# Causal attention turned round: queries on partitions, one exponential, probabilities turned by TensorE

## The chip, the core and the metric

The program runs on one core of a Trainium2 chip. Its engines work side by side and wait for each other on semaphores: TensorE (PE: matmuls, with its weight loads as PEld), VectorE (DVE), ScalarE (ACT), GpSimd (POOL) and SyncE (SP, which issues the DMAs). Every engine executes its own list of instructions strictly in order, so an instruction that waits also holds up all that stand behind it. The metric is the device time of one launch in microseconds, lower is better.

## What is computed

A block of attention with 16 heads of 64, over 4 batches of 1024 tokens, followed by a gated residual, two layers of windowed attention, and MLPs. Only the first part is touched:

```python
q, k, v = jnp.einsum('bsx,xAnh->Abnsh', input, w)        # b=4, s=1024, x=128, n=16, h=64
q = q + q_bias[:, None, :]
a = jnp.einsum('bnqh,bnkh->bnqk', q, k) * h ** (-0.5)
...
a = a + relative_causal(pos_scores)                      # a term of the distance q - k
mask = jnp.tril(jnp.ones((s, s), dtype=bool))
a = jax.nn.softmax(jnp.where(mask, a, NEG_INF), axis=-1)
o = jnp.einsum('bnqk,bnkh->bqnh', a, v).reshape(b, s, n * h)
out = o @ (out_kernel * (fan_in * fan_out) ** (-0.25)) + out_bias
```

The position term is folded into the product of q and k: a head's q and k have 64 rows of their own and further rows of sines and cosines. Precision is kept by splitting each factor into a rounded high part and a low remainder (`qh`, `ql` and so on, fp32r), and by adding three products: high by high, high by low, low by high.

## The kernel before

`add_attention` (L378) works through 64 heads (4 batches of 16), two heads to a pair, four heads to an iteration of the loop. A head's causal score matrix is 8 by 8 tiles of 128, of which the lower 36 are needed.

Keys lie on the partitions. `STEPS` has 12 steps (NS) for a head: a block of 128 keys by up to 512 queries. At each step PE makes the scores `st` of the next step with three matmuls and, on the diagonal, a bf16 mask (`scores`, L574 to L585); ACT takes the exponential twice, as `p32` and as rounded `ph` (`exp`, L707, L709); DVE, or POOL for four of the steps, subtracts them to the remainder `pl` (`low_part`, L789, L849); and PE adds three matmuls into `po` (`outputs`, L597 to L600). `vh` and `vl` carry a block of ones between the two heads' values, so that the sum of the probabilities comes out in the same matmul.

Since keys lie on partitions, a query's maximum cannot be had from `st`. So PE computes the scores of the next head a second time, with queries on partitions and from the high parts alone, in 12 pieces with 8 masks (`max_piece`, L556 to L566); DVE reduces each (L773), PE turns the 8 columns of maxima (`turn_max`, L572), and a DMA writes them, negated, as row 96 of `qh`, where they meet a row of ones in `kh`. This spares the exponential a bias.

Between the steps stand the projections of the next pair, 10 uses of one bank `g0` (`PROJ`, placed by `PROJ_AT`; L528 to L530, turns of v in L548), and the products with `wo` in `g1` (L607). DVE and ACT take them (L686 to L799), POOL adds and splits the queries (L858, L864) and multiplies by the reciprocal of the sum (`normalise`, L871). The order on every engine is the order of these Python loops: `PROJ_AT`, `QH_AT`, `MAX_AT`, `BY_POOL`, `SUM_AT` and the rest say at which step each piece stands.

Of the kernel before, what the change touches and what calls it, by code (L numbers as in the profile page):

```python
# [5 lines left out]
F32 = mybir.dt.float32  # L6
F32R = mybir.dt.float32r
# [6 lines left out]
P = 128  # L14
# [43 lines left out]
def add_mod_and_weights(nc, m, i, scratch):  # L58

    with ExitStack() as ctx:  # L60
# [15 lines left out]
        masks = sb("masks32", [P, 4 * P])  # L76
# [58 lines left out]
        def _(dve):  # L135
# [161 lines left out]


def allocate_attention(nc, ctx):
# [4 lines left out]
    a.vh = [sb(f"vh{p}", [P, TILES, 3, DH], F32R) for p in range(2)]  # L304
    a.vl = [sb(f"vl{p}", [P, TILES, 3, DH], F32R) for p in range(2)]
    a.ph = sb("ph", [P, 3, CH], F32R)
    a.pl = sb("pl", [P, 3, CH], F32R)
    a.ou = [sb(f"ou{e}", [P, S]) for e in range(2)]
# [4 lines left out]
    a.gate = sb("gate", [P, B])  # L313
    a.gate_bias = sb("gate_bias", [P, B])
    return a


def prepare_attention(m, i):
# [3 lines left out]
    def work(nc, ctx, sem):  # L322
        tables_in, high, settled, gates = sem("tables_in"), sem("position_high"), sem("settled"), sem("gates")
        T = slice(DH, DH + FREQS)
        tk = a.ou[0]

        def sync(sp):
            sp.dma_start(tk[T, :], i["tk"]).then_inc(tables_in, 16)
            sp.dma_start(a.qa[:, :], i["qa"]).then_inc(tables_in, 16)

        def between(act, n):

            h = n - 2
            if h == 0:
                act.wait_ge(tables_in, 32)
# [3 lines left out]
        def gpsimd(pool):  # L339
            for h in range(SLOT):  # L340
                ones = pool.memset(a.kh[h][96:97, :].bitcast(F32), 1.0)

            ones.then_inc(settled, 1)
            pool.wait_ge(settled, 1)
            for p in range(2):
                pool.memset(a.vh[p][:, :, 1, :].bitcast(F32), 1.0)
                pool.memset(a.vl[p][:, :, 1, :].bitcast(F32), 0.0)
            for v in (a.vh[1], a.vl[1]):
                pool.memset(v[:, TILES - 1, 0:3:2, :].bitcast(F32), 0.0)
            pool.memset(a.ph[:, (NS - 1) % 3, :].bitcast(F32), 0.0)  # L350
            pool.memset(a.pl[:, (NS - 1) % 3, :].bitcast(F32), 0.0)
            pool.memset(a.ot[:, :], 0.0)
            pool.memset(a.rb[:, :], 0.0)
            pool.memset(a.ou[1][:, :], 0.0)
            pool.memset(a.den[:, 1, :], 1.0).then_inc(settled, 1)
            pool.wait_ge(settled, 2)

            pool.wait_ge(tables_in, 32)
# [4 lines left out]
            pool.wait_ge(settled, 3)  # L363
# [14 lines left out]
def add_attention(nc, m, i, scratch, dinv):  # L378

    ITERS = PAIRS // 2 * B
    PREP = 10  # L390
    with ExitStack() as ctx:
# [4 lines left out]

        a = m.att
        kh, kl, vh, vl, ph, pl, ou, den, rb, ot, qa, gate = (
            a.kh, a.kl, a.vh, a.vl, a.ph, a.pl, a.ou, a.den, a.rb, a.ot, a.qa, a.gate)
        qh = [sb(f"qh{h}", [P, S], F32R) for h in range(SLOT)]  # L400
        ql = [sb(f"ql{h}", [P, S], F32R) for h in range(SLOT)]
# [3 lines left out]
        qt = sb("qt", [P, 2, CH])  # L405
        vt = sb("vt", [P, S])
        p32 = sb("p32", [P, 3, CH])
        mxp = sb("mxp", [P, 2, NPC])
        mrow = sb("mrow", [TILES, 2, P], F32R)
        rcp = sb("rcp", [P, 2, TILES])  # L410
        st = [ps(f"st{k}") for k in range(2)]
        sm = [ps(f"sm{k}") for k in range(2)]
        po = [ps(f"po{k}") for k in range(2)]
        g0, g1 = ps("g0"), ps("g1")

# [3 lines left out]
        g0_ready = sem("g0_ready")  # L419
        g0_by_dve, g0_by_act = sem("g0_by_dve"), sem("g0_by_act")  # L420
        g1_ready, g1_read = sem("g1_ready"), sem("g1_read")
        qt_ready, qf_ready = sem("qt_ready"), sem("qf_ready")
        qsum_ready = sem("qsum_ready")
        qh_ready, ql_ready = sem("qh_ready"), sem("ql_ready")
        kh_ready, kl_ready = sem("kh_ready"), sem("kl_ready")
        sm_ready, mx_done = sem("sm_ready"), sem("mx_done")
        mx_ready, mrow_in = sem("mx_ready"), sem("mrow_in")
        st_ready, pt_ready, pv_done = sem("st_ready"), sem("pt_ready"), sem("pv_done")
        pl_by_dve, pl_by_pool = sem("pl_by_dve"), sem("pl_by_pool")
        vh_ready, vl_ready = sem("vh_ready"), sem("vl_ready")  # L430
        ou_ready = sem("ou_ready")
        den_in, rcp_ready, dinv_out, rb_in = sem("den_in"), sem("rcp_ready"), sem("dinv_out"), sem("rb_in")
        ot_ready = sem("ot_ready")

        PROJ = [("q", 0, 0), ("q", 0, 1), ("k", 0, 0), ("k", 0, 1), ("q", 1, 0), ("q", 1, 1),
                ("v", 0, 0), ("v", 0, 1), ("vt", 0, 0), ("vt", 0, 1)]
# [5 lines left out]
        LATE_PIECES = []
        BY_DVE = [s for s in range(NS) if s not in BY_POOL]
        MAX_AT = [0, 0, 1, 1, 2, 3, 4, 4, 6, 6, 7, 7]
        MROW_AT, RCP_AT, OUT_AT = 8, 4, (4, 6)

        def pieces_at(s):  # L450
            return [p for p in range(NPC) if MAX_AT[p] == s]

        SUM_AT, NORM_AT = (2, 3), 9

        def low_parts(n, s):

            if s in BY_POOL:
                return pl_by_pool, len(BY_POOL) * n + BY_POOL.index(s) + 1
            return pl_by_dve, len(BY_DVE) * n + BY_DVE.index(s) + 4

        def at(places, e, s):
            return [n for n in range(len(places)) if places[n] == (e, s)]

        def cols(c, j):
            return slice(_half(c, j), CH)

        block = ctx.enter_context(nc.Block())

        @block.sync
        def _(sp):  # L470
# [15 lines left out]
            def reciprocals(n, e):  # L486

                row = 64 * (1 - e)

                sp.wait_ge(ou_ready, 2 * n + 4)  # L490
                sp.dma_start(den[:, e, :], ou[e][row:row + 1, :].rearrange("a (p t) -> a p t", t=TILES))\
                  .then_inc(den_in, 16)
                sp.wait_ge(rcp_ready, n + 2)
                sp.dma_start(dinv[e].rearrange("(p t) -> p t", t=TILES), rcp[:, e, :]).then_inc(dinv_out, 16)
                sp.wait_ge(dinv_out, 16 * (n + 1))
                sp.dma_start(rb[64 * e:64 * e + 64, :], dinv[e:e + 1].broadcast_to([64, S])).then_inc(rb_in, 16)

            def send_max(slot, par, use):

                sp.wait_ge(g1_read, use)  # L500
# [1135 lines left out]
```

## Time and profile before

| | us |
|---|---|
| median of 3 runs (2586.04 to 2589.44) | 2587.59 |
| the profiled execution's own time | 2586.31 |
| its span, first to last instruction | 2584.5 |
| set-up, first layer norm | 0 to 82.8 |
| attention | 82.8 to 1568.6 |
| the rest | 1568.6 to 2584.5 |

Engine totals over the span are PE 2298.2 us busy, DVE 2006.8, ACT 1633.3 and POOL 1213.9. They are averages over stages. In the rows further down, a timeline row gives start, duration, engine, line, operation, and output and input; neighbours of one kind may be joined with a count (x2). Matmuls overlap in the array, so what one costs is the distance from its start to the next start, and not its duration. The same holds to a lesser degree for ACT and DVE.

### The profile page before, as it was taken

Reading aid. Unit: us, or ns where it says so; the run is one execution under the profiler, and the core shown is the slowest. Engines: PE = TensorE matmul, PEld = TensorE weight load, DVE = VectorE, ACT = ScalarE, POOL = GpSimd, SP = SyncE. Lnnn points to the kernel's source line nnn. Section 1 sums busy time; section 2 is a strip of 40 time slices with the busy share of each in tenths; the row PEclk is TensorE's granted clock in tenths of the full one; section 3 lists DMA queues with packets and bytes.
Section 4 is the critical chain, followed back from the end, with each engine's and each line's share of the span. In section 5 each row is a group of like instructions: output and inputs, shape, how many; then the busy total and the mean of one; then the engine's idle time right before and its main releaser. Section 6 shows DMA issues by size and latency. Waiting matters only on the chain. (4 is left out here: it accounts for less than half of the span.)

```text
span 2584.5 us, 50243 instructions
## 1 busy us (share of the span) xinstructions
PE 2298.2 (89%) x14809; PEld 1737.5 (67%) x14875; DVE 2006.8 (78%) x3295; ACT 1633.3 (63%) x3896; POOL 1213.9 (47%) x903
## 2 busy tenths in 40 slices
PE   5599999999999999999999994788888878988877
PEld 2277777777777777777777771566665456766634
DVE  4488888888888888888888885787776567787755
ACT  2266666666666666666666661688886348888832
POOL 2255555555555555555555553344443124444410
PEclk9599999999999999999999996899999889899979
DMA  4000000000000000000000002011110001011100
GB/s 158 27 19 23 19 30 23 30 23 30 23 30 22 31 22 20 29 23 30 23 30 23 30 23 90 21 26 26 26 24 20 0 13 29 21 28 24 24 5 32
DMA packets 53093, 74.18 MB, mean 29 GB/s; under 512 B 24426, under 2 KB 31516, under 8 KB 52484
## 3 DMA queue, kind: packets, MB, share of 16 engines
q1 hardware_dynamic: 53060, 73.78, 9.7%
q8 instruction: 16, 0.26, 0.0%
q14 instruction: 17, 0.14, 0.0%
HBM read 48.32 MB, written 6.55 MB: 21 GB/s over the span
## 5 line engine op out<-in xcount | busy, mean ns | idle before, releaser
L707 ACT ACTIVATE p<-st 128x512 f32<-128x512 f32 (+3 forms) x769 | 377.1, 490 | 469.5 <-PE st L585 383.1
L773 DVE TENSOR_REDUCE mxp<-sm 128x1 f32<-128x512 f32 (+3 forms) x780 | 405.0, 550 | 120.2 <-PE sm L566 98.3
L849 POOL TENSOR_TENSOR pl<-p,ph 128x512 fp32r<-128x512 f32 (+1 forms) x256 | 294.2, 1149 | 348.3 <-ACT ph L709 326.3
L789 DVE TENSOR_TENSOR pl<-p,ph 128x512 fp32r<-128x512 f32 (+3 forms) x512 | 420.6, 838 | 18.1 <-ACT ph L709 15.9
L709 ACT ACTIVATE ph<-st 128x512 fp32r<-128x512 f32 (+3 forms) x769 | 373.4, 486 | 0.0
L1361 POOL TENSOR_TENSOR pb_l<-pb_l,rs_l 128x512 f32<-128x512 f32 x128 | 158.8, 1240 | 369.1 <-DVE rs_l L1309 369.1
L597 PE MATMUL po<-ph,vh 128*128 128x512 f32 (+3 forms) x769 | 312.2, 406 | 0.0
L600 PE MATMUL po<-pl,vh 128*128 128x512 f32 (+3 forms) x769 | 273.5, 356 | 9.7 <-DVE pl L789 9.7
L864 POOL TENSOR_TENSOR ql<-qf,qh 96x512 fp32r<-96x512 f32 x132 | 183.3, 1389 | 206.0 <-ACT qh L698 206.0
L563 PE MATMUL sm<-kh,qh 96*128 96x512 f32 (+3 forms) x780 | 271.9, 399 | 1.1 <-DVE mxp L773 1.1
L581 PE MATMUL st<-qh,kh 97*128 97x512 f32 (+3 forms) x769 | 267.9, 348 | 2.9 <-DMA qh<-mrow 2.9
L582 PE MATMUL st<-ql,kh 96*128 96x512 f32 (+3 forms) x769 | 268.6, 349 | 0.0
L583 PE MATMUL st<-qh,kl 96*128 96x512 f32 (+3 forms) x769 | 266.9, 347 | 0.0
L598 PE MATMUL po<-ph,vl 128*128 128x512 f32 (+3 forms) x769 | 265.1, 345 | 0.0
L1191 ACT ACTIVATE pb_l<-s_ps_l,nm_l,r_l 128x128 f32<-128x128 f32 x512 | 226.9, 459 | 0.0
L858 POOL TENSOR_TENSOR qf<-qf,qt 32x512 f32<-32x512 f32 x132 | 180.7, 1369 | 98.1 <-DVE qf L756 83.7
L600 PEld LDWEIGHTS po<-pl,vh 128*128 128x128 f32 x769 | 145.2, 189 | 48.4 <-DVE pl L789 30.1
L598 PEld LDWEIGHTS po<-ph,vl 128*128 128x128 f32 x769 | 146.3, 190 | 32.6 <-issue 15.3
L597 PEld LDWEIGHTS po<-ph,vh 128*128 128x128 f32 x769 | 147.9, 192 | 29.4 <-issue 15.3
L871 POOL TENSOR_TENSOR ot<-ou,rb 64x1024 f32<-64x1024 f32 x65 | 155.1, 2386 | 21.8 <-POOL pl L849 11.1
L563 PEld LDWEIGHTS sm<-kh,qh 96*128 96x128 f32 x780 | 154.2, 199 | 15.6 <-DVE mxp L773 3.7
L1092 PE MATMUL s_ps_l<-kT_l,qT_l 64*64 64x128 f32 x2112 | 151.0, 284 | 14.1 <-issue 10.8
(186 smaller groups left out, 5568.8 us busy)
## 6 DMA issues: line engine op xcount, KB each, us to landing
vs_l<-v_l SPq DMA_DIRECT2D x140, 128.0 KB, 2.3
wts<-split_weights SPq DMA_DIRECT2D x34, 512.0 KB, 3.4
rb<-denominators SPq DMA_DIRECT2D x64, 256.0 KB, 3.4
split_weights<-whl SPq DMA_DIRECT2D x2, 2048.0 KB, 7.0
wo<-in_wo_dram SPq DMA_DIRECT2D x34, 64.0 KB, 1.7
X<-in_xT_dram SPq DMA_DIRECT2D x1, 2048.0 KB
tab_of<-in_rot_dram SPq DMA_DIRECT2D x2, 1024.0 KB
out_dram<-X SPq DMA_DIRECT2D x4, 512.0 KB
```

Source lines behind the costliest of these rows:

```text
L563: mm = pe.matmul(out[:, 0:w], qh[slot][0:96, P * t:P * t + P], kh[slot][0:96, k0:k0 + w], start=True, stop=not diag)
L581: pe.matmul(out[:, 0:w], kh[slot][0:97, k], qh[slot][0:97, x], start=True, stop=False)
L582: pe.matmul(out[:, 0:w], kh[slot][0:96, k], ql[slot][0:96, x], start=False, stop=False)
L583: mm = pe.matmul(out[:, 0:w], kl[slot][0:96, k], qh[slot][0:96, x], start=False, stop=j < 4 * c)
L597: pe.matmul(out, hi, ph[:, s % 3, 0:w], start=(j == 0), stop=False)
L598: pe.matmul(out, lo, ph[:, s % 3, 0:w], start=False, stop=False)
L600: pe.matmul(out, hi, pl[:, s % 3, 0:w], start=False, stop=(j == 4 * c + 3)).then_inc(pv_done, 1)
L707: act.activation(p32[:, s % 3, 0:w], st[s % 2][:, 0:w], ACT.Exp)
L709: act.activation(ph[:, s % 3, 0:w], st[s % 2][:, 0:w], ACT.Exp).then_inc(pt_ready, 1)
L773: dve.tensor_reduce(mxp[:, par, p:p + 1], sm[p % 2][:, 0:PIECES[p][2]], AX.X, ALU.max).then_inc(mx_done, 1)
L789: dve.tensor_tensor(pl[:, s % 3, 0:w], p32[:, s % 3, 0:w], ph[:, s % 3, 0:w].bitcast(F32), ALU.subtract)\
L849: pool.tensor_tensor(pl[:, s % 3, 0:w], p32[:, s % 3, 0:w], ph[:, s % 3, 0:w].bitcast(F32), ALU.subtract)\
```

## The change

The score matrix is now made once, with queries on partitions.

- **Units.** `PAIRED` has 4 units for a head; each handles one large query tile (7, 8, 5 or 6 blocks of 128 keys wide, PSUM tile `scA`) and one small (1 to 4 blocks, `scB`). PE makes three products over each, and adds the mask as a fp32r matmul (`identr` by `nat`).
- **Maximum and exponential.** DVE takes the row maximum straight from `scA` or `scB` (`nm`, 8 reductions a head). ACT takes one exponential for each tile with `nm` as bias, and has the row sum accumulated into `den`. The 12 maximum pieces, the turn of the maxima, `mrow` and its DMA, `den`'s DMA, the second exponential and the blocks of ones are gone.
- **Turns.** Outputs need keys on partitions, so PE turns the 36 blocks of `p32` in 10 loads of up to four, alternating between the banks `turned0` and `turned1`. ACT copies each load to `ph` (rounded) and DVE subtracts for `pl`, straight from PSUM, in 12 parts a head. Load l waits for DVE to have finished load l-2.
- **Outputs.** `v` holds the high and low parts of one head side by side, 128 columns of weights. One matmul gives high and low sums in the two halves of `po`; per head 20 + 20 matmuls, in two groups that stand after the scores of units 0 and 2. ACT copies the halves to `oh` and `ol`, and POOL adds them.
- **Projections** stand in groups in units 1 and 3 and alternate between the banks `g00` and `g01` with the `wo` products: `SEQUENCE`, `EARLY`, `LATE`. POOL makes both parts of q (4 operations a head), DVE's separate q sum is gone, and DVE makes all low parts of the probabilities.

```diff
+PAIRED = [(6, 0), (7, 1), (4, 2), (5, 3)]
+PARTS = [(0, 0, 6, 0, 4, 0), (0, 1, 6, 4, 7, 0), (0, 1, 0, 0, 1, 3), (1, 2, 7, 0, 4, 0), ...
+    SEQUENCE = [("q", 1), ("q", 0), ("v", 0), ("vt", 0), ("k", 0), ("k", 1),
+                ("o", 0), ("q", 1), ("q", 0), ("v", 1), ("vt", 1), ("o", 1)]
+    EARLY = {(0, 1): [0], (0, 3): [3], (1, 1): [6], (1, 3): [10]}
+    LATE = {(0, 1): [1, 2], (0, 3): [4, 5], (1, 1): [7, 8, 9], (1, 3): [11]}
...
+            def scores(u, s, qs, ks):
+                t = PAIRED[u][s]
+                rows = slice(P * t, P * t + P)
+                for k0 in range(0, P * (t + 1), CH):
+                    k = slice(k0, min(k0 + CH, P * (t + 1)))
+                    mm = three(sc[s][:, k], qh[qs][:, rows], ql[qs][:, rows], kh[ks][:, k], kl[ks][:, k],
+                               k.stop < rows.stop)
+                mm = pe.matmul(sc[s][:, rows], m.identr[:, :], m.nat[:, :], start=False, stop=True)
+                mm.then_inc(sc_ready[s], 1)
...
+            def turn(n, l):
+                ...
+                    pe.wait_ge(pl_ready, NPARTS * n + NPARTS + parts(l - 2)[-1] + 1)
...
+                        elif k == 2:
+                            pe.wait_ge(qf_ready, 4 * g + 3)
+                            pe.wait_ge(w_in[1 - q], 16 * it + 16 + 16 * q)
+                            use(0, "v", 0, 0, 1 - q, (it + q) & 3)
...
+                            for s in range(2):
+                                pe.wait_ge(exp_done[s], NP4 * n + u + 1)
+                                if u < NP4 - 1:
+                                    scores(u + 1, s, e, 2 * q + e)
...
+                            if u == 0:
+                                pe.wait_ge(pl_ready, NPARTS * n + NPARTS)
+                                pe.wait_ge(out_taken, 2 * n + 1)
+                                outputs((2, 4), 1 - e, q if e == 1 else 1 - q)
+                            for l in loads(u)[:2]:
+                                turn(n, l)
+                            for k in EARLY.get((e, u), []):
+                                g0_use(k)
+                            for l in loads(u)[2:]:
+                                turn(n, l)
+                            for k in LATE.get((e, u), []):
+                                g0_use(k)
...
+                act.activation(p32[s][u % 2][:, 0:w], sc[s][:, 0:w], ACT.Exp, bias=nm[:, s, u % 2:u % 2 + 1],
+                               accum_out=den[:, e, t:t + 1]).then_inc(exp_done[s], 1)
...
+                            for l in loads(u - 1):
+                                high_parts(n, l)
+                            if u == 1:
+                                take_out(2 * n + 1, slice(1, 3), 1 - e)
```

On PE, before, in the second and third steps of a head: scores, a maximum piece, a projection and outputs follow each other closely, each group of three short.

```order
L581 MATMUL st0<-qh0,kh0 128x256
L582 MATMUL st0<-ql0,kh0 128x256
L583 MATMUL st0<-qh0,kl0 128x256
L585 MATMUL st0<-masks,identb 128x128
L560 REGISTER_ALU
L563 MATMUL sm0<-kh1,qh1 128x384
L566 MATMUL sm0<-masks,identb 128x128
```

On PE, now, in unit 1 of the first head of a pair, after the scores of unit 2 (`REGISTER_ALU` and `ISA` rows are where the semaphore values are made):

```order
L511 REGISTER_ALU
L516 MATMUL turned0<-ident,p32A1 128x128 x4
L511 REGISTER_ALU
L516 MATMUL turned1<-ident,p32A1 128x128 x4
L558 REGISTER_ALU
L476 REGISTER_ALU
L476 ISA
L476 MATMUL g00<-HH,wts0 128x512
L477 REGISTER_ALU
L477 MATMUL g00<-HL,wts0 128x512
L478 MATMUL g00<-HH,wts0 128x512
L511 REGISTER_ALU
```

Behind these stand a load into `turned0` again, the projection into `g01`, and one more into `g00`. So each bank is filled, and wanted back within the same unit.

On DVE, now, in the same unit: remainders and maxima alternate, and the query (L733) is taken from `g00` only after them.

```order
L756 TENSOR_REDUCE nm<-scA 128x1
L765 REGISTER_ALU
L769 TENSOR_TENSOR plA<-turned0,phA 128x4x128
L756 TENSOR_REDUCE nm<-scB 128x1
L765 REGISTER_ALU
L769 TENSOR_TENSOR plA<-turned1,phA 128x4x128
```

The next DVE row that computes is the taking of `g00` as `qf`. Before, DVE took a projection right after the step in which PE had made it.

## Rows read from the trace of the kernel before

**Rows 1.** Busy time by window, steady attention: window, length, busy us, PEclk, DMA, GB/s.

```profile
200.00:600.00 400.00, 393.04 (x2144) 310.43 (x2144) 341.38 (x559) 261.75 (x577) 225.13 (x162) 1.00 0.08 26
```

**Rows 2.** POOL's final multiply, once a head: the tile's summary, then its 64th row.

```profile
L871 POOL TENSOR_TENSOR ot<-ou,rb x65: 2338/2387/2397, 148.2 to 1560.3; 64x1024 f32<-64x1024 f32 x65
...
1547.20 2.39 POOL L871 TENSOR_TENSOR ot<-ou,rb 64x1024 f32<-64x1024 f32 x1 [0.17 <-POOL pl L849]
```

**Rows 3.** PE timeline, steady attention: start us, duration us, line, matmul, width.

```profile
804.73 0.28 PE L600 MATMUL po<-pl,vh 128*128 128x256 f32 x1
804.85 0.39 PE L581 MATMUL st<-qh,kh 97*128 97x512 f32 x1
805.09 0.40 PE L582 MATMUL st<-ql,kh 96*128 96x512 f32 x1
...
816.03 0.28 PE L582 MATMUL st<-ql,kh 96*128 96x128 f32 x1
816.14 0.28 PE L583 MATMUL st<-qh,kl 96*128 96x128 f32 x1
...
817.20 0.44 PE L600 MATMUL po<-pl,vh 128*128 128x384 f32 x1 [0.29 <-DVE pl L789]
817.48 0.40 PE L581 MATMUL st<-qh,kh 97*128 97x512 f32 x1
...
827.96 1.02 PE L607 MATMUL g<-ot,wo 128*128 128x512 f32 x2
...
835.36 0.61 PE L548 MATMUL g<-ident,vt 128*128 128x128 f32 x4
835.72 0.48 PE L597 MATMUL po<-ph,vh 128*128 128x512 f32 x1
```

**Rows 4.** DVE groups by shape, 400 to 1600: busy us, mean ns, idle before.

```profile
L773 DVE TENSOR_REDUCE mxp<-sm 128x1 f32<-128x512 f32 x312 | 208.1, 681 | 17.1 <-PE sm L563 17.1
L768 DVE TENSOR_TENSOR vl<-g,vh 128x512 fp32r<-128x512 f32 x52 | 35.7, 686 | 12.0 <-ACT vh L691 12.0
L773 DVE TENSOR_REDUCE mxp<-sm 128x1 f32<-128x128 f32 x103 | 29.4, 285 | 33.1 <-PE sm L566 33.1
```

**Rows 5.** DVE timeline: two reductions of 512 columns in a row.

```profile
807.43 1.28 DVE L773 TENSOR_REDUCE mxp<-sm 128x1 f32<-128x512 f32 x2
```

**Rows 6.** ACT timeline, attention and, last two, local attention with bias and accumulator.

```profile
803.85 0.60 ACT L707 ACTIVATE p<-st 128x512 f32<-128x512 f32 x1 [1.07 <-PE st L583]
804.34 0.59 ACT L709 ACTIVATE ph<-st 128x512 fp32r<-128x512 f32 x1
...
816.71 0.28 ACT L707 ACTIVATE p<-st 128x128 f32<-128x128 f32 x1
816.88 0.27 ACT L709 ACTIVATE ph<-st 128x128 fp32r<-128x128 f32 x1
...
1804.57 0.45 ACT L1191 ACTIVATE pb_l<-s_ps_l,nm_l,r_l 128x128 f32<-128x128 f32 x1
...
1805.01 0.46 ACT L1191 ACTIVATE pb_l<-s_ps_l,nm_l,r_l 128x128 f32<-128x128 f32 x1
```

**Rows 7.** POOL's group for the low part of q, by shape.

```profile
L864 POOL TENSOR_TENSOR ql<-qf,qh 96x512 fp32r<-96x512 f32 x104 | 144.4, 1388 | 164.4 <-ACT qh L698 164.4
```

**Rows 8.** PE at the start and the end of attention.

```profile
82.76 0.80 PE L528 MATMUL g<-HH,wts 128*128 128x512 f32 x1 [11.27 <-DMA wts<-split_weights]
...
127.71 0.52 PE L581 MATMUL st<-qh,kh 97*128 97x384 f32 x1
...
1551.86 0.27 PE L600 MATMUL po<-pl,vh 128*128 128x128 f32 x1
...
1567.80 0.75 DVE L799 SCALAR_TENSOR_TENSOR X<-g,gate,X 128x512 f32<-128x512 f32 x1 [2.17 <-PE g L676]
```

**Rows 9.** The page: granted TensorE clock in tenths, by fortieths of the span.

```profile
PEclk9599999999999999999999996899999889899979
```

**Rows 10.** Busy time by window, local attention: columns as in rows 1.

```profile
1740.00:1780.00 40.00, 34.34 (x366) 27.30 (x368) 31.15 (x57) 34.02 (x101) 17.89 (x15) 0.96 0.12 26
```

More of the change, by code:

```diff
@@ L417, in add_attention @@
+        turned = [ps(f"turned{k}") for k in range(2)]
+        po = ps("po")
+        g0 = [ps(f"g0{k}") for k in range(2)]
         w_in = [sem("wA_in"), sem("wB_in")]
         wo_in = [sem("woA_in"), sem("woB_in")]
[L419 to L424, printed above, removed]
+        g0_ready, v_taken, added = sem("g0_ready"), sem("v_taken"), sem("added")
@@ L445, in add_attention @@
[L445 to L459, printed above, removed]
@@ new lines, in add_attention, with loads, parts, half_block @@
+        rcp_ready, dinv_out, rb_in = sem("rcp_ready"), sem("dinv_out"), sem("rb_in")
+        summed, ot_ready = sem("ot_summed"), sem("ot_ready")
+        block = ctx.enter_context(nc.Block())
+        def loads(u):
+            return sorted({l for w, l, *_ in PARTS if w == u})
+        def parts(l):
+            return [k for k in range(NPARTS) if PARTS[k][1] == l]
+        def half_block(buf, t, j0, j1):
+            half = P * (t % 2)
+            return buf[0 if t >= 4 else 1][:, j0:j1, half:half + P]
@@ new lines, in outputs @@
+            def outputs(tiles, e, q):
+                for x, t in enumerate(tiles):
+                    b = 0 if t >= 4 else 1
+                    for j in range(t + 2):
+                        cols = slice(0 if j <= t else P, 2 * P)
+                        to = slice(2 * P * x + cols.start, 2 * P * x + cols.stop)
+                        w = v[q][:, j, e, :, :].rearrange("p a d -> p (a d)")
+                        pe.matmul(po[:, to], w, ph[b][:, j, cols], start=(j == 0), stop=False)
+                        mm = pe.matmul(po[:, to], w, pl[b][:, j, cols], start=False, stop=(j == t + 1))
+                mm.then_inc(pv_done, 1)
@@ L678, in _, with take @@
+            outputs((2, 4), 1, 1)
+            pe.wait_ge(wo_in[1], 16 * ITERS + 16)
+            pe.wait_ge(ot_ready, HEADS + 3)
+            pe.wait_ge(vl_ready, 4 * ITERS + 2)
+            use(0, "o", 0, 0, 1, 0)
+            pe.wait_ge(added, 4 * ITERS + 1)
+            use(1, "o", 1, 0, 1, 0)
         @block.scalar
         def _(act):
-            def project(n, p, before):
-                what, e, c = PROJ[n]
+            def take(k, count, what, c, p):
                 x = slice(CH * c, CH * c + CH)
-                act.wait_ge(g0_ready, PREP * before + n + 1)
+                src = g0[k % 2]
+                act.wait_ge(g0_ready, count + 1)
@@ new lines, in next_exp, with high_parts @@
+            def next_exp(n, u, s, e):
+                if u < NP4 - 1:
+                    exp(n, u + 1, s, e)
+                else:
+                    exp(n + 1, 0, s, 1 - e)
+            def high_parts(n, l):
+                act.wait_ge(pt_ready, NLOADS * n + l + 1)
+                for k in parts(l):
+                    _, _, t, j0, j1, at = PARTS[k]
+                    src = turned[l % 2][:, P * at:P * (at + j1 - j0)].rearrange("p (j w) -> p j w", w=P)
+                    act.activation(half_block(ph, t, j0, j1), src, ACT.Copy).then_inc(ph_ready, 1)
@@ new lines, in take_out @@
+            def take_out(count, which, e):
+                act.wait_ge(pv_done, count)
+                for rows, to in ((slice(0, DH), oh), (slice(DH, P), ol)):
+                    dst = to[DH * e:DH * e + DH, :].rearrange("p (a w) -> p a w", w=2 * P)[:, which, :]
+                    ins = act.activation(dst, po[rows, :].rearrange("p (a w) -> p a w", w=2 * P), ACT.Copy)
+                ins.then_inc(out_taken, 1)
+            for k, (what, c) in enumerate(FIRST):
+                if what != "q":
+                    take(k, k, what, c, 0)
@@ L723, in _ @@
+            for s in range(2):
+                exp(0, 0, s, 0)
             with act.Fori(0, ITERS) as it:
@@ L802, in _ @@
-            for n in range(PREP):
-                project(n, 0, 0, 0, first=True)
-            for p in range(NPC):
-                max_piece(p, 0, 0)
-            join_max(0, 0)
-            max_rows(0, 0, 0)
+            for k, (what, c) in enumerate(FIRST):
+                take(k, k, what, c, 0, 0, 0, 0, 0, 0)
+            for s in range(2):
+                maximum(0, 0, s)
             with dve.Fori(0, ITERS) as it:
```

620 lines of the change are left out of this document (269 added, 351 removed).

## The prediction, on record before the changed kernel ran

> **What bounds the kernel now.** Attention is 1485.8 us of the 2584.5, from the first projection at 82.76 to the last addition at 1567.80 + 0.75 [rows 8]; nothing after it changes. I read the busy times of a steady window first [rows 1]: PE is busy 393 us of 400 at full clock, DVE 341, ACT 262, POOL 225. PE's list of matmuls is the bound, and PE hardly waits. The reader should see next what a head costs: POOL's last multiply comes once a head, first at 148.2 and the 64th time at 1547.2 [rows 2], so a head takes (1547.2 - 148.2)/63 = **22.2 us**. The loop starts near 127.7 and ends at 1551.9 [rows 8].
>
> **What a PE instruction costs** is the distance between starts [rows 3]: 0.235 us for 512 columns (804.85 to 805.09), 0.12 for 256, 0.115 for 128 (816.03 to 816.14), and by interpolation 0.18 for 384. So 128 columns cost as much as 256. Four fp32 turns take 0.36 until the next group starts, three distances, so a turn is also 0.12. A `wo` product is two instructions of 1.02 us together, of which 0.16 overlaps with what follows: 0.9. Where PE waited for DVE, the first matmul after it took 0.28 to the next start in place of 0.18 (817.20 to 817.48): each stall costs 0.1 on top.
>
> The Trainium skill, "TensorE: Matmul & The Clock Gate", section "Back-to-back issue gap", gives 134 cycles (56 ns) between isolated matmuls of 128 columns and about 81 ns with a weight load between. By the 56 ns the 36 turns and 8 masks of a head would cost about 2.6 us less than by the rows. Here each has its own weights and the rows measure 0.115, so the row decides.
>
> **PE's work after**, per head:
> - Scores. Tiles 6, 7, 4, 5 (7, 8, 5, 6 blocks): 3 x (0.235 + 0.18), 3 x 0.47, 3 x (0.235 + 0.115), 3 x (0.235 + 0.12). Tiles 0 to 3: 3 x 0.115, 0.12, 0.18, 0.235. Sum 6.65. Eight fp32r masks at 0.115: 0.9. Together 7.6.
> - Turns: 36 x 0.115 = 4.1.
> - Outputs: 40 matmuls of 256 columns or 128, 40 x 0.117 = 4.7. This is what the change saves: the outputs were 3 x 2.2 = 6.65, and the maxima with their 8 masks are gone (2.2 + 1.0).
> - Projections are as before: (24 x 0.235 + 8 x 0.115 + 2 x 0.9)/2 = 4.2.
>
> Sum **20.6 us**, 1.6 less than the 22.2 of now. If PE never waited, the kernel would gain some 100 us in the loop.
>
> **The other engines' work.** DVE [rows 4, 5]: 681 ns at 512 columns and 285 at 128 is 0.132 for each further block. Two reductions in a row end after 1.28, so the second starts 0.60 after the first, 0.08 less than a duration. 8 maxima over 36 blocks: 8 x 0.07 + 36 x 0.132 = 5.3. 12 remainders (nearest row: `vl` from PSUM, 686 ns): 12 x 0.08 + 4.75 = 5.7. Taking two q, half of two `wo` products, four k halves and two v turns a pair: about 4.1. Together 15.2, less than the 18.9 of now (341 us in 18.0 heads). ACT [rows 6]: 0.49 between starts at 512 columns and 0.17 at 128, 0.107 per block. With bias and accumulator a 128-column exponential takes 0.44 to the next start, 0.27 more. That row has a scale from memory too, so the surcharge lies between 0 and 0.27; I take the row. 8 exponentials 6.5, 12 rounded copies 4.6, 4 half copies of `po` 2.4, projections 2.2: 15.7. POOL [rows 7]: 4 x 1.39 + 2 x 2.39 = 10.3. Nobody but PE is full. **So the question is the waits.**
>
> **The walk.** Since `scA` and `scB` exist once each and `turned` twice, every unit hands work PE to DVE to ACT to PE to ACT to DVE to PE. I laid out one pair of heads from the distances above, with 0.05 us from DVE or ACT to a waiting engine and 0.2 (DVE) or 0.28 (ACT) from the end of a matmul's distance to its reader (my estimates: the duration is 0.16 longer than the distance [rows 3], plus 0.05 to 0.1). Time 0 is PE's start on unit 0's list in the first head:
>
> - Unit 0: scores of tiles 7 and 1 to 1.98, outputs to 4.3, loads 0 and 1 to 5.2. DVE has both maxima by 3.3, ACT both exponentials by 4.8, before PE wants them: the 2.3 us of outputs hide them. No stall.
> - Unit 1: scores to 7.05, loads 2 and 3 to 7.97, q to 8.67. Then load 4 needs load 2's remainder: ACT's copy starts at 7.8, DVE's subtraction ends 9.1. **Stall 0.5.** q0 to 10.1; v wants bank `g00`, which DVE empties only after two remainders and two maxima, at 10.9. **Stall 0.8.** v to 11.6.
> - Unit 2: scores to 13.6, outputs to 15.9, loads 5 and 6 to 16.8. POOL has both parts of q ready at 16.7 (four operations of 1.3 with 0.2 between, from 10.9): no stall, but with 1.39 each one of 0.3.
> - Unit 3: scores of the next head to 18.65, loads 7 and 8, turn of v to 19.8. Load 9 needs load 7's remainder, done at 20.7 (DVE has a maximum of 1.0 in between). **Stall 0.95.** k0 to 21.9. k1 wants bank `g01`, so the turned v must pass ACT (behind an exponential of 1.1) and DVE, at 22.55. **Stall 0.7.** k1 to 23.3.
> - Second head: DVE still subtracts four k halves until 2.9 after its start, so unit 0's exponentials come 0.15 late. Unit 1: loads 3 and 4 wait 0.2; q0 in `g00` waits 0.8 for the `wo` product to be added, v in `g01` 0.3 for q. Unit 3: load 9 waits 0.95.
>
> The pair takes 46.6 us, of which 41.1 is work. Eight stalls add 0.1 each, POOL 0.3: 47.7, **23.9 us a head**, 1.7 more than now. These stalls do not average out, since each hangs on the order of the lists.
>
> **Start and end.** Ten projections in one bank, 12 maximum pieces and a DMA take 82.8 to 127.7 before the loop. After: two q, two k, then v and turns through two banks at half clock (0.43 for 512 columns) until about 95.4, scores of unit 0 to 98.9, maximum and exponential to 100.6: 27 us sooner. The clock reads 5 tenths in the second fortieth and 9 from the third [rows 9], so the loop's first piece ran at half clock before; after, a loop starting earlier and with gaps will, I estimate, be at half clock for 17 us and lose 8.5. After the loop: outputs 2.5, copies 1.3, sum and multiply 5.2, two products at half clock 4.6: 13.6.
>
> **Sum.** 100.6 + 8.5 + 64 x 23.9 + 13.6 = 1652, against 1568.6: +84. Span 2668, execution 2670 (1.8 more than the span, as before), and the median was 1.3 above the profiled execution: **2671 us**. Break-even is 22.6 us a head: only if stalls are 2 us a head instead of 3.3 is nothing lost.
>
> **Rivals.**
> 1. Shorter waits: the exponential's surcharge is near 0 rather than 0.27, restarts cost nothing, DVE and ACT start sooner after a matmul. For it: all intervals under 0.3 us here are estimates. Against it: most of the stalls lie behind DVE durations that rows give. Half of the stalls gone is 22.3 a head, 2568 us; **faster or even**.
> 2. PE stays the bound as now, 20.9 a head with a few waits like those of now: 2478 us. This needs ACT and DVE to run ahead, which lists of this order and one bank for each scores tile hardly allow. Against it: the distances of 128 columns and the waits above.
> 3. More waits or clock: with PE working 86% of the time the granted clock may sag. In local attention a window with PE busy 34.3 of 40 has 0.96 [rows 10], and the page reads 9 for most of that stretch [rows 9], so some hundredths: 0.04 x 20.6 = 0.8 a head, +50 us, 2720. If POOL's split of q is late, each head waits for it at unit 3: every 0.1 us more than 1.39 for an operation is 0.4 a head, 26 us in all. Both together pass 2740. The nearest row for POOL is the 1.39, the far bound the 2.39 of the same number of elements on 64 partitions.
> 4. The change doesn't do what it says (the loads do not overlap at all): outside the walk, over 2800.
>
> **Chances.** Walk as laid out (2619 to 2715): 0.50. Rival 1: 0.22, most of it below 2582. Rival 2: 0.09. Rival 3: 0.16. Rival 4: 0.03. The range that holds 8 of 10 goes from 2550 to 2750. Beyond 0.2% (5 us, about what can be told from no change): faster 0.24, within 0.03, slower 0.73. The few times between the walk and rival 1 make "same" small.
>
> **What would show it.** Right: 23 to 24.6 us between two of POOL's last multiplies; PE idle before turns (on DVE's `pl`) in every unit 1 and 3 and before the projections (on DVE's `qf`, `vl` and `X`), some 3 us a head together, in pieces of 0.2 to 1; no idle before outputs; granted clock at least 0.96; loop start near 100. Wrong: PE idle before the scores (then the maximum and exponential are late: rival 3's kind), PE idle on POOL's `ql`, PE busy over 95% (rival 2), 128-column fp32r matmuls or turns at another distance than 0.115, an exponential of 1024 columns that takes other than 1.2 us to the next start.

## The result, and the profile after

| | before | after |
|---|---|---|
| median (range) | 2587.39 us (2586.04 to 2589.44) | 2616.27 us (2614.19 to 2623.42) |
| ratio, 95% interval | | 1.0116 [1.0095, 1.0136] |
| first projection | 82.76 | 84.17 |
| attention ends (last addition of `X`) | 1568.55 | 1594.41 |
| a head in the loop | 22.2 us | 23.02 us |

The kernel is slower, by 28.9 us where +84 was forecast. In the profiled executions attention ends 25.9 us later. The rest took 1027.3 us from there to the span's end and 1015.9 before, but this execution of after was 7 us above its median, so most of that difference is its own.

POOL's last multiply, once a head. The columns are those of [rows 2].

```profile
116.74 2.36 POOL L841 TENSOR_TENSOR ot<-oh,rb 64x1024 f32<-64x1024 f32 x1 [0.52 <-POOL oh L835]
...
1544.02 2.38 POOL L841 TENSOR_TENSOR ot<-oh,rb 64x1024 f32<-64x1024 f32 x1 [0.17 <-POOL oh L835]
```

Both are first heads of a pair, 62 heads apart: (1544.02 - 116.74)/62 = 23.02 us. The steady window, as [rows 1]:

```profile
200.00:600.00 400.00, 367.93 (x2395) 312.74 (x2394) 270.95 (x468) 268.18 (x625) 165.80 (x107) 1.00 0.11 25
```

PE went from 98% busy to 92%, DVE from 341 us to 271, ACT stayed level, POOL fell. No engine is full any more: PE's waits count now. The next view sums them over 400 to 1400, some 21.7 pairs of heads: what PE waited for, us in all, times, longest.

```profile
PE turned L516 <- DVE plA L769: 38.8, 65, 0.8
PE g L476 <- DVE qf L733: 17.7, 22, 1.0
PE g L476 <- DVE X L750: 12.8, 22, 0.6
PE g L476 <- DVE vhl L745: 9.4, 21, 0.5
```

That is 78.7 us or 3.62 a pair, in six waits. A wait's figure leaves out 0.16 us, by which a matmul's duration exceeds its distance, so a wait of about that length shows as next to nothing. The PE timeline has them one by one (from one pair):

```profile
797.85 0.44 PE L516 MATMUL turned<-ident,p32B 128*128 128x128 f32 x2 [0.28 <-DVE plA L769]
799.95 0.50 PE L476 MATMUL g<-HH,wts 128*128 x1 [0.96 <-DVE qf L733]
...
809.71 0.66 PE L516 MATMUL turned<-ident,p32B 128*128 128x128 f32 x4 [0.76 <-DVE plA L769]
811.57 0.49 PE L476 MATMUL g<-HH,wts 128*128 x1 [0.50 <-DVE vhl L745]
...
823.02 0.50 PE L476 MATMUL g<-HH,wts 128*128 x1 [0.58 <-DVE X L750]
...
833.79 0.66 PE L516 MATMUL turned<-ident,p32B 128*128 128x128 f32 x4 [0.76 <-DVE plA L769]
```

In order: load 4 and `v`'s projection in unit 1 of the first head; load 9 and k1 in its unit 3; q0 in unit 1 of the second head; load 9 in its unit 3. The wait of `v`'s projection is 0.96 here and 0.64 in the next pair, and goes on so by turns. Two more waits, in unit 1 of the second head, are found only by distances:

```profile
820.23 1.02 PE L487 MATMUL g<-ot,wo 128*128 128x512 f32 x2
821.30 0.44 PE L516 MATMUL turned<-ident,p32B 128*128 128x128 f32 x2
...
823.60 0.40 PE L478 MATMUL g<-HH,wts 128*128 x1
824.01 0.50 PE L476 MATMUL g<-HH,wts 128*128 x1
```

Load 4 starts 1.07 after the `wo` product, where x1 and x2 below have 0.86; DVE's remainder of load 2 ends at 821.25, just ahead of it. `v`'s projection starts 0.41 after the matmul before it, in place of 0.235. So these are waits of 0.21 and 0.18, in every pair. On DVE, the place of the longest wait reads like this:

```profile
797.11 0.69 DVE L769 TENSOR_TENSOR plA<-turned,phA 128x512 fp32r<-128x512 f32 x1 [0.52 <-ACT phA L673]
797.71 0.55 DVE L756 TENSOR_REDUCE nm<-scB 128x1 f32<-128x384 f32 x1
798.18 0.68 DVE L769 TENSOR_TENSOR plA<-turned,phA 128x512 fp32r<-128x512 f32 x1
798.77 0.74 DVE L733 SCALAR_TENSOR_TENSOR qf<-g,bias,qa 128x512 f32<-128x512 f32 x1
```

`g00` was full at 797.6 (its last matmul starts at 797.18). DVE comes to it at 798.77, behind a maximum and a remainder, and PE, which wants the bank at 798.8, goes on at 799.95.

The beginning and the end of attention:

```profile
86.89 0.54 PE L476 MATMUL g<-HH,wts 128*128 128x512 f32 x1
87.27 0.39 PE L477 MATMUL g<-HL,wts 128*128 128x512 f32 x1
87.50 0.40 PE L478 MATMUL g<-HH,wts 128*128 128x512 f32 x1
...
98.10 0.50 PE L476 MATMUL scA<-kh,qh 128*128 128x512 f32 x1 [1.87 <-ACT p32A L659]
...
1571.19 1.02 PE L487 MATMUL g<-ot,wo 128*128 128x512 f32 x2
```

```profile
1587.43 2.34 POOL L841 TENSOR_TENSOR ot<-oh,rb 64x1024 f32<-64x1024 f32 x1 [8.12 <-DMA rb<-denominators]
```

The distance between 512-column matmuls falls from 0.43 to 0.235 at 87.27. The loop begins at 98.10 and ends at 1572.2. After it, POOL stands for 8.12 us before the last head's multiply, waiting for a DMA.

### The profile page after: what moved, and what is told of

It is laid out like the page before. It is cut to its first block and busy times, and to the rows that moved or that the text cites. A ratio compares the mean times of both kernels' runs of the same rounds, so it can differ in the third digit from the quotient of the medians.

```text
span 2621.7 us, 48585 instructions
## 1 busy us (share of the span) xinstructions
PE 2255.0 (86%) x16021; PEld 1790.6 (68%) x16087; DVE 1788.7 (68%) x3022; ACT 1694.6 (65%) x4151; POOL 1009.4 (39%) x702
## 5 line engine op out<-in xcount | busy, mean ns | idle before, releaser
L769 DVE TENSOR_TENSOR plA<-turned,phA 128x512 fp32r<-128x512 f32 (+3 forms) x512 | 289.6, 587 | 341.5 <-ACT phA L673 336.8
L659 ACT ACTIVATE p32A<-scA,nm 128x896 f32<-128x896 f32 (+3 forms) x257 | 245.8, 956 | 250.3 <-DVE nm L756 250.3
L756 DVE TENSOR_REDUCE nm<-scA 128x1 f32<-128x896 f32 (+3 forms) x257 | 262.2, 1020 | 94.3 <-PE scA L503 88.6
L673 ACT ACTIVATE phA<-turned 128x512 fp32r<-128x512 f32 (+3 forms) x512 | 237.4, 516 | 104.2 <-PE turned L516 103.4
L516 PE MATMUL turned<-ident,p32A 128*128 128x128 f32 x1664 | 231.1, 276 | 0.0
L528 PE MATMUL po<-phA,vhl 128*128 128x256 f32 (+1 forms) x902 | 220.1, 282 | 0.0
L529 PE MATMUL po<-plA,vhl 128*128 128x256 f32 (+1 forms) x902 | 213.2, 282 | 0.0
L476 PE MATMUL scA<-kh,qh 128*128 128x512 f32 (+3 forms) x514 | 205.1, 399 | 1.9 <-ACT p32A L659 1.9
L477 PE MATMUL scA<-kl,qh 128*128 128x512 f32 (+3 forms) x514 | 184.5, 359 | 0.0
L478 PE MATMUL scA<-kh,ql 128*128 128x512 f32 (+3 forms) x514 | 183.8, 358 | 0.0
L516 PE MATMUL turned<-ident,p32B 128*128 128x128 f32 x640 | 118.9, 284 | 59.2 <-DVE plA L769 57.5
```

The costliest lines, as they stand in the source:

```text
L476: pe.matmul(out, w_hi, x_hi, start=True, stop=False)
L477: pe.matmul(out, w_hi, x_lo, start=False, stop=False)
L478: return pe.matmul(out, w_lo, x_hi, start=False, stop=stop)
L516: mm = pe.transpose(turned[l % 2][:, P * (at + j - j0):P * (at + j - j0) + P], src[:, P * j:P * j + P], m.ident[:, :])
L528: pe.matmul(po[:, to], w, ph[b][:, j, cols], start=(j == 0), stop=False)
L529: mm = pe.matmul(po[:, to], w, pl[b][:, j, cols], start=False, stop=(j == t + 1))
```

## The experiments

The theory: PE's work is as laid out in the prediction and the loss over it is waiting, made by the order in which DVE and PE take two banks. Its rival: the loss is work (turns, dearer instructions), and the waits would come back elsewhere if mended. "A head" below is the distance of POOL's last multiplies over 62 heads; "waits" are those of PE over 400 to 1400, as above. Before, on the same chips, took 2587.28 (x1 to x4), 2589.19 (x5 to x8) and 2585.95 (x9, x10). Since these differ by up to 3 us, runs of different sets are compared by the time of a head as well, 64 of which make the loop.

| kernel | us | ratio to before | a head | PE's waits, us (count) |
|---|---|---|---|---|
| after | 2616.27 | 1.0116 | 23.02 | 78.7 (130) |
| x1 a quarter of the remainders | 2555.99 | 0.9867 [0.9848, 0.9886] | 22.10 | 50.3 (112) |
| x2 turns twice | 2791.53 | 1.0777 [1.0756, 1.0798] | 25.82 | 36.4 (75) |
| x3 reciprocals in rows | 2607.52 | 1.0082 [1.0062, 1.0103] | as after | as after |
| x4 DVE takes q earlier | 2599.89 | 1.0043 [1.0027, 1.0059] | 22.80 | 73.2 (110) |
| x5 PE projects earlier | 2594.77 | 1.0017 [1.0002, 1.0032] | 22.67 | 62.0 (88) |
| x6 x4, x5 and ACT | 2595.27 | 1.0023 [1.0009, 1.0037] | 22.69 | 57.5 (110) |
| x7 and PE's q | 2594.88 | 1.0034 [1.0020, 1.0048] | 22.69 | 66.2 (132) |
| x8 and the second q | 2561.61 | 0.9891 [0.9872, 0.9911] | 22.22 | 46.1 (131) |
| x9 x6 without ACT | 2577.51 | 0.9970 [0.9957, 0.9983] | 22.45 | 56.3 (67) |
| x10 x8, ACT in one head | 2543.71 | 0.9835 [0.9817, 0.9854] | 21.98 | 38.8 (112) |

**x1, a quarter of DVE's remainders.**

```diff
-  src = turned[l % 2][...].rearrange("p (j w) -> p j w", w=P)
-  dve.tensor_tensor(half_block(pl, t, j0, j1), src, half_block(ph, t, j0, j1)...
+  src = turned[l % 2][...].rearrange("p (j w) -> p j w", w=P)[:, :, 0:32]
+  dve.tensor_tensor(half_block(pl, t, j0, j1)[:, :, 0:32], src, half_block(ph, t, j0, j1)[:, :, 0:32]...
```

> The changed kernel, but DVE makes the remainder only for the first 32 of every 128 queries (the rest of the low part stays zero, so three quarters of it are left out of the result). PE and ACT do the same work. Waits theory (a head is 23.0 us = about 20.7 us of PE work + 2.3 us of waits behind DVE): each remainder of four blocks takes 0.2 us instead of 0.6, most waits before load 4, load 9, v and k1 shrink, a head falls to 21.2 to 21.8 us, the kernel to 2500 to 2545 us. Work theory (the turns and masks themselves cost PE more than the sum said): no change, 2610 to 2620 us.

Measured 2556: 60 us less, with every PE instruction left in its place. A faster DVE gains, so a good part of the loss is waiting; but the gain misses the expected range by 11 us, since only 0.70 us a head of the waits went (1.81 to 1.11). What stayed hangs on ACT as well:

```profile
PE g L476 <- DVE vhl L745: 18.5, 22, 0.9
PE turned L516 <- DVE plA L769: 16.2, 45, 0.4
PE g L476 <- DVE qf L733: 10.8, 23, 0.6
PE g L476 <- DVE X L750: 4.8, 22, 0.2
```

The wait for `vhl`, which needs ACT's copies of the turned v first, is longer than in after (18.5 against 9.4): once load 9 comes earlier, the k1 projection does too.

**x2, each block turned twice.**

```diff
-  for j in range(j0, j1):
+  for j in [j for j in range(j0, j1) for r in range(2)]:
```

> The changed kernel with each of the 36 turns of a head made twice into the same place (same result). Prices a turn on PE. At 0.115 us each this adds 4.1 us of PE work a head; some of it falls into waits of now where a load isn't itself what is waited for, so 3.3 to 4.3 us a head, 2825 to 2895 us in all. If a turn really cost 0.2 us or more in this kernel (work theory), over 7 us a head, above 3060 us. If the turns lay wholly in the shadow of waits for DVE and ACT, less than 2 us a head, under 2745 us.

2.80 us more a head for 36 turns more, 0.078 each. PE's waits fell at once from 1.81 to 0.94 a head (36.4 us in 38.7 heads). With these 0.87 back, a turn is (2.80 + 0.87)/36 = 0.10 us, near the 0.115 of the rows. The waits also became fewer, 1.9 a head in place of 3.0, each with the 0.16 that its figure leaves out; with that the turn is 0.107. So a turn costs a little less than the price of the rows and not 0.2. The head grew by 2.8, between the expected 3.3 to 4.3 and the under 2 of turns that lie wholly in the shadow of waits: about a quarter of the added turns ran inside waits, more than had been allowed for. The page's own group gives 276 ns for a turn, a duration; charged by that, 36 would be 9.9 us.

**x3, reciprocals written as rows of 32 bytes.** The rows reach `rb` in another order, so this kernel times only the transfer.

```diff
-  sp.dma_start(dinv[e].rearrange("(t p) -> p t", p=P), rcp[:, e, :], ...
+  sp.dma_start(dinv[e].rearrange("(p t) -> p t", t=TILES), rcp[:, e, :])
```

> The changed kernel with the 1024 reciprocals of a head written to memory in the order in which they lie in SBUF (32 bytes a partition instead of 4-byte pieces; so they reach the wrong queries). In the trace of the changed kernel the last head's rows come 8 us after the DMA was issued, and POOL's last multiply waits for them. Theory: in the loop this DMA is hidden, at the end it is not: 6 to 8 us less, 2608 to 2611 us, all of it after the loop. Rival: it also holds up the loop through the wo product, then the time per head falls by 0.1 us or more and the gain is over 14 us.

8.7 us less by the medians, 0.7 more than the range's end. A head takes 23.02 as before, so the gain lies after the loop. The DMA queue of after, and then of x3 (start, issue time):

```profile
1573.79 0.38 SPq L449 DMA_DIRECT2D denominators<-rcp  x1
1582.41 0.45 SPq L452 DMA_DIRECT2D rb<-denominators  x1
```

```profile
1573.42 0.33 SPq L449 DMA_DIRECT2D denominators<-rcp  x1
1574.84 0.46 SPq L451 DMA_DIRECT2D rb<-denominators  x1
```

From one issue to the next, which waits for it to land: 8.62 us with elements of 4 bytes, 1.42 with rows of 32. The kernel before wrote in rows, and its last pair of issues, at 1555.42 and 1556.85, is 1.43 apart; so this cost came with the change. In the loop this lies beside other work and costs nothing; for the last head it stands on the path. POOL's last multiply follows its sum without a wait in x3, and attention ends so:

```profile
1585.27 0.75 DVE L749 SCALAR_TENSOR_TENSOR X<-g,gate,X 128x512 f32<-128x512 f32 x1 [0.96 <-PE g L486]
```

The loop of x3 ends at 1571.8 and attention at 1586.0, 14.2 later, where after takes 22.2: 8.0 less in the traces.

**x4, DVE takes q before the second maximum of unit 1.**

```diff
   next_maximum(n, u, 0)
   low_parts(n, loads(u)[0])
+  if u == 1:
+      for k in EARLY[e, u]:
+          empty(k)
   next_maximum(n, u, 1)
   low_parts(n, loads(u)[1])
-  for k in EARLY[e, u]:
-      empty(k)
+  if u == 3:
+      for k in EARLY[e, u]:
+          empty(k)
```

> The changed kernel, but in unit 1 DVE takes the projection bank g00 (q in the first head, the wo product in the second) right after load 2's remainder, ahead of scB's maximum and load 3's remainder. Nothing else moves. Waits theory: PE's wait for qf before v (0.8 us a pair) and for X before q (0.6 us a pair) go, v's wait in the second head may grow by 0.2: 1.0 to 1.4 us less a pair, 32 to 45 us in all, 2571 to 2584 us. Rival (what PE no longer waits for here it waits for at outputs or the next exponential, since scB's maximum comes later): under 10 us, above 2606 us.

A gain of 16, half of the expected. The first head's wait for `qf` before `v` is gone, as expected, while load 4's wait of 0.28 stays. In the second head the 0.58 for `X` is gone too, but `v`'s projection, whose wait was to grow by 0.2, now waits 1.09 for `qf`:

```profile
802.72 0.66 PE L516 MATMUL turned<-ident,p32B 128*128 128x128 f32 x4 [0.76 <-DVE plA L769]
804.58 0.50 PE L476 MATMUL g<-HH,wts 128*128 x1 [0.49 <-DVE vhl L745]
817.46 0.50 PE L476 MATMUL g<-HH,wts 128*128 x1 [1.09 <-DVE qf L733]
```

The bank emptied early in the second head is filled early, and the next projection stands before the other bank, whose q DVE takes last in the unit, after two more remainders. So part of the wait moved, to another place than the rival named (outputs or the next exponential), where nothing waits.

**x5, PE has one projection more ahead of load 9.** A copy of `EARLY` and `LATE` for PE alone:

```diff
+  PE_EARLY = {(0, 1): [0], (0, 3): [3, 4], (1, 1): [6], (1, 3): [10, 11]}
+  PE_LATE = {(0, 1): [1, 2], (0, 3): [5], (1, 1): [7, 8, 9], (1, 3): []}
```

> Edit: on PE alone, one projection more (k0, and the wo product of the second pair) stands ahead of load 9 in unit 3. Theory (the waits are made by the order of the lists, each is as long as what PE has to do before it): in the second head load 9's wait of 0.76 and its restart are filled by the wo product; in the first head the wait only moves behind k0, to the turned v. So some 0.85 a pair, 32 pairs: -27 us, 2585 to 2593. Rival (DVE's own list sets the pace in unit 3): no change, since the remainder then ends no earlier and the next wait takes the place; 2612 to 2620.

2594.77, 21.5 less, where 27 was expected, and 2 us over the range, about as much as the kernel before took more in this set than beside after (2589.19 to 2587.39). The two waits of 0.76 at load 9 are gone, and the one for `vhl` grew from 0.50 to 1.19, as expected for the first head. Waits fell by 16.7 us in the window, to four a pair.

**x6, x4 and x5 together, and ACT takes the turned v before `scA`'s exponential.**

```diff
+  for k in EARLY[e, u]:
+      empty(k)
   next_exp(n, u, 0, e)
-  for k in EARLY[e, u]:
-      empty(k)
```

> Edit: the earlier taking of g00 on DVE in unit 1 (as in the run before), the PE order of the run beside it, and ACT copies the turned v before its exponential of scA in unit 3. Theory of waits: both heads lose the wait at load 9 and at k1 (0.76 + 0.50 + 0.76 and three restarts of 0.1) as well as one of the two at unit 1: some 2.7 us a pair, 32 pairs, -88 us: 2515 to 2545. Rival (waits add up no further, since DVE and ACT are late as a whole): not below the sum of the two single edits, 2573.

2595.27: nothing over x5 alone, and 50 us above the expected range. The rival (not below 2573) stands against the theory of waits, but it had not expected two edits to bring nothing either. A wait appears that after did not have, on ACT, 44 times:

```profile
PE g L478 <- DVE qf L735: 23.9, 22, 1.1
PE scA L478 <- ACT p32A L661: 16.0, 44, 0.4
PE g L478 <- DVE vhl L747: 11.4, 22, 0.6
PE turned L518 <- DVE plA L771: 6.2, 22, 0.3
```

**x9, x6 with ACT's order as in after.** Run later, to tell whether the third edit ate what the first brought.

> Edit: the run with three edits, but ACT keeps its order of the kernel after (scA's exponential ahead of the turned v). In that run 44 waits of 0.36 before scA's scores, behind ACT's exponential, stood against 22 shorter waits for the low part of v (0.52 in place of 1.15). Theory (ACT's copy of v only shifts the wait from the projection to the next scores): the waits for scA go, those for the low part of v are 1.1 to 1.2 again, and the time is equal, 2590 to 2600. Rival (the exponential and the copy wait for different things, and the DVE move is what gained nothing): v's wait stays near 0.5, and the time falls by 20 to 2575.

```profile
PE g L478 <- DVE vhl L747: 25.2, 22, 1.2
PE g L478 <- DVE qf L735: 24.9, 23, 1.1
PE turned L518 <- DVE plA L771: 6.2, 22, 0.3
```

The waits moved just as the theory says: `scA`'s are gone, those for `vhl` are 1.15 again. The time did not stay equal, though, nor did it fall by the rival's 20 for the rival's reason: it fell by 17.8 between the medians, of which the two sets' before kernels account for 3, and by 0.49 a pair (22.69 to 22.45 a head), 15.6 us in the loop. The two sets of waits are nearly as long (56.3 us and 57.5), but three a pair in place of five. Each leaves out 0.16 us in its figure and has its slow restart; two waits more a pair, at 0.16 + 0.1, are 17 us over 32 pairs. That is near the 15.6; it was worked out after the run, and no run tests it by itself. ACT's move cost what x4's brought, and x4 and x5 do add up: x9's head is 0.57 us shorter than after's, and the single gains are 0.22 and 0.36.

**x7, PE makes the second q ahead of load 4** (`PE_EARLY` of units 1: `[0, 1]` and `[6, 7]`).

> As the run before it, and PE makes q (the next item of the sequence) ahead of load 4 in unit 1 too. Theory of waits: load 4 or 3 is late by 0.3 to 0.5 in unit 1, and q's 0.7 of work fills that: 10 to 15 us less than the run before it. Rival: q's bank g01 is then wanted before DVE has emptied it, which costs as much: equal to it within 5.

2594.88, equal to x6: the rival. Load 4's wait is gone (6.2 us in x6's window), but the waits for `qf` rose from 23.9 us in 22 waits to 33.9 in 44, and 5.0 us for `X` are new.

**x8, DVE takes the second head's second q right after `scB`'s maximum.**

```diff
   next_maximum(n, u, 1)
+  if (e, u) == (1, 1):
+      empty(7)
   low_parts(n, loads(u)[1])
...
   for k in LATE[e, u]:
-      empty(k)
+      if k != 7:
+          empty(k)
```

> As the run before it, and in the second head DVE takes the second query from its bank right after the maximum of scB, before load 3's remainder. Theory of waits: the wait of 1.09 before the projection in the second head's unit 1, seen once the first one was mended, goes: 0.9 to 1.0 a pair, 30 us less than the run before it, some 2485 to 2505, faster than both kernels. Rival: load 3's remainder is then late for a turn by the 0.7 that the taking lasts, and PE waits there instead: equal to the run before it.

33.3 less than x7, 0.92 a pair in the loop where 0.9 to 1.0 was expected. The total lies 57 above the expected range because x6 and x7, from which it was counted, had come out so much higher. The wait of 1.09 is now 0.16:

```profile
798.37 0.50 PE L478 MATMUL g<-HH,wts 128*128 x1 [0.23 <-DVE X L752]
799.49 0.51 PE L478 MATMUL g<-HH,wts 128*128 x1 [0.16 <-DVE qf L735]
810.27 0.50 PE L478 MATMUL scA<-kh,qh 128*128 128x512 f32 x1 [0.37 <-ACT p32A L661]
```

**x10, ACT's move in the first head alone** (the edit of ACT's list against after).

```diff
+  if e == 0:
+      for k in EARLY[e, u]:
+          empty(k)
   next_exp(n, u, 0, e)
-  for k in EARLY[e, u]:
-      empty(k)
+  if e == 1:
+      for k in EARLY[e, u]:
+          empty(k)
```

> Edit: the fastest kernel so far (first query and second query taken early, PE's projections ahead of the second loads), but ACT takes the turned v before scA's exponential in the first head of a pair alone. In the second head the bank with the turned v is not wanted again until the next unit 1, so there the copy has no hurry. Theory: one of the two waits of 0.37 for scA's exponential in each pair goes and nothing comes in its place: 0.37 to 0.47 a pair, 32 pairs, 12 to 15 us less: 2545 to 2550. Rival: DVE, which takes the low part of v after ACT, is held up and PE waits for the sum X or a remainder instead: 2558 to 2565.

2543.71, 17.9 less than x8 between the medians and 15.9 in the loop (22.22 to 21.98 a head), a little more than the 12 to 15 expected. The waits for ACT's exponential halve (16.4 us to 7.8), and nothing takes their place:

```profile
400.00:1400.00 1000.00, 959.74 (x6290) 827.02 (x6290) 711.93 (x1229) 707.24 (x1638) 427.11 (x273) 1.00 0.12 26
```

PE is 96% busy. This version computes the same as after with the same instructions, and is faster than both kernels: 1.65% less than before, 72.6 us less than after. So the change's work does pay, and its loss is made by the order of the lists. x4 to x10 change nothing but the order.

## Why the prediction was right and wrong

The direction, the mechanism and the place of each wait held; the size did not: +84 was forecast and +29 measured. By its own terms:

| term | forecast | measured |
|---|---|---|
| start of the loop | 100.6 | 98.1 |
| lost to the clock | 8.5 | 0 |
| 64 heads | 64 x 23.9 = 1529.6 | 1572.2 - 98.1 = 1474.1, 23.03 each |
| after the loop | 13.6 | 1594.4 - 1572.2 = 22.2 |
| attention ends | 1652 | 1594.4 |

**The step that failed is the head's sum: 47.7 us a pair was forecast against 46.04 measured**, 53 us over 32 pairs; the rest of the 55.5 in the table is rounding. By distances, the six waits of the profile (3.62 a pair, and 0.16 for each) make 4.6, and the two hidden ones 0.4.

| a pair | forecast | measured |
|---|---|---|
| work of PE | 41.1 | 40.4 (what is left) |
| waits | 5.5 | 5.0 |
| POOL late with q | 0.3 | 0 |
| restarts | 0.8 | about 0.7 |

- Waits. The six were laid out as 0.5, 0.8, 0.95, 0.7, 0.8 and 0.95, together 4.7, and measured 4.6. This part of the walk, where DVE's durations decide, was right in the sum and within 0.2 for each on the average (`v`'s projection took 0.96 for 0.8). In the second head's unit 1, 0.2 at load 4 came as 0.21, and 0.3 before `v` as 0.18. The late exponential (0.15) isn't in the trace, and the rest of the 5.5 is rounding.
- Restarts: the first matmul after a wait takes 0.34 to the next start in place of 0.235 (799.95 to 800.29), as charged. After a wait before turns it is about 0.06.
- POOL: the walk found no wait with 1.3 for an operation, and 0.3 was added because the rows said 1.39. PE never waited for `ql`. The group of after has 1.294 for the remainder, and for the rounding, whose second operand is a single column, less:

```profile
L829 POOL TENSOR_TENSOR ql<-qf,qh 128x512 fp32r<-128x512 f32 x87 | 112.6, 1294 | 6.8
...
L827 POOL TENSOR_TENSOR qh<-qf,zero 128x512 fp32r<-128x512 f32 x87 | 90.6, 1041 | 490.4 <-DVE qf L733 490.4
```

- Work, the largest part: small prices were a little high, many times over. Eight turns start at 795.84 and the second matmul of the projection behind them at 796.95; less 0.235 for the first, that is 0.109 a turn, and not 0.115. The 80 turns of a pair make 0.5 of it. 512 columns take 0.233 (800.53 to 801.46 for four), 60 times a pair, and a `wo` product 0.86 for 0.9: 0.2 more. (The list of the scores adds up to 6.7 and not to the 6.65 written there; the 20.6 a head stands with either.)

All four go the same way, and only POOL's is an allowance for something that might be late: 10 us in the whole, put into the likeliest value and not into the range. The clock's 8.5 is another. Without both the forecast would have been 2653, still far above 2616: the greater part is the work's prices and the waits.

**The clock** (8.5 us, measured 0). Rows 9 were read as if a young loop must run at half clock. Windows of after, then of before:

```profile
80.00:100.00 20.00, 11.25 (x47) 8.16 (x48) 7.18 (x12) 7.50 (x13) 4.60 (x4) 0.82 0.15 56
100.00:120.00 20.00, 18.33 (x128) 16.02 (x127) 12.46 (x23) 13.95 (x32) 9.37 (x6) 1.00 0.11 18
```

```profile
80.00:100.00 20.00, 8.24 (x15) 4.17 (x15) 6.95 (x10) 3.52 (x6) 5.06 (x4) 0.50 0.16 59
100.00:120.00 20.00, 13.33 (x32) 7.35 (x32) 7.95 (x14) 4.93 (x7) 5.07 (x4) 0.50 0.00 0
```

Before, one bank spread the projections over 45 us with gaps between them, at 1.2 GHz all the while (granted clock 0.50). After, seven matmuls follow each other without a gap from 84.17, and the rest run at 2.4 GHz. So the loop began at full clock, and nothing was lost. That the second bank is the reason fits these rows, but no run changes it alone. In the loop the clock stayed at 1.00 with PE at 92%, so rival 3's clock sag did not come either.

**After the loop** (13.6, measured 22.2). The missing term is the DMA of the reciprocals: the prediction has outputs, copies, sum, multiply and products, but between sum and multiply it forgot that `rb` must have come. x3 gives it: with rows of 32 bytes the end is 14.2, near the forecast 13.6, so the transfer costs 8.0. This miss goes the other way, and made the total look better than the loop's forecast was. The Trainium skill, "DMA: Bandwidth & Descriptors", section "Why small descriptors are slow (HBM only)", says that each small descriptor carries fixed costs that don't shrink with it. By that rule a write in 4-byte pieces is worse than one in 32-byte pieces of the same total; the two queue views above agree, with 8.62 against 1.42 us.

**The rivals.** The head landed half way to rival 1's 22.3, but hardly for its reasons: restarts do cost 0.1 before projections, and ACT and DVE hardly start sooner, since the waits are nearly as laid out. Only the exponential's surcharge was smaller, 0.19 for 0.27 (below). Rival 2's 20.9 a head stays far, but x10 reaches 21.98 by order alone. So the prediction's doubt, that "lists of this order" do not allow it, was about the order and not about the work. Not tried: a version with no wait left. By my estimate from x10, whose 38.8 us of waits in 45.5 heads are 0.85 a head, and whose 112 waits leave out 0.16 each, 0.4 more, some 80 us remain to be had in this way, and up to 16 with the restarts.

## What to carry to other kernels

When two engines hand small banks to each other, lay the lists out by hand with distances between starts: here that placed all eight waits, and gave their sum as 5.2 where 5.0 came. Then do not add reserves to the sum; put them in the range. And take the price of what is done 80 times from many in a row: 0.006 us on a turn is 15 us here. Look for waits of 0.2 us by distances, since the profile's figure hides them. Mend waits by looking at who has the bank next: an edit that empties a bank sooner gains only if the list behind it does not stop at the other bank (x4, x7), and two edits on two engines add up while a third on a third engine can take one back (x6, x9). Look at the last round of a loop on its own, for a transfer that is hidden in every round but this one.

## What the runs showed of the hardware

- An exponential with bias and accumulator issues a second row. On ACT's timeline of x8:

```profile
813.29 1.11 ACT L661 ACTIVATE p32A<-scA,nm 128x1024 f32<-128x1024 f32 x1 [2.23 <-DVE nm L758]
814.31 0.19 ACT L661 ACTIVATION_READ_ACCUMULATOR p32A<-scA,nm 128x1 f32 x1
814.40 0.47 ACT L661 ACTIVATE p32B<-scB,nm 128x256 f32<-128x256 f32 x1
```

  The next exponential starts 1.11 after the first, where [rows 6] give 0.49 + 4 x 0.107 = 0.92 for 1024 columns alone: 0.19 for both.
- A quarter of PE's instructions in the loop are fp32 turns, with 238 of its 920 busy us between 400 and 1400, and the granted clock read 1.00 throughout. The Trainium skill, "TensorE: Matmul & The Clock Gate", section "Part 4: PE-mode transpose", says that transposes don't bring the clock to its full level. No run here has turns alone; among other matmuls they did not lower it, nor did twice as many in x2, where it also read 1.00.
- 1024 elements of 4 bytes take 8.6 us from a DMA's issue to the next that waits for it, six times as long as 128 rows of 32 bytes.
